# Second choice's one-hots and table products of the second layer's first routing, moved behind the first layer's last sums

## The edit

In the routing of the second layer's first group (layer 1, group 0) the last three of 17 steps are dropped: the two steps with the one-hots of the second choice, and the one in which TensorE makes the tables. VectorE makes those one-hots inside the sums of group 1 instead, the first half (with the tile products) before the third part's sums and the second half before the last normalisation. TensorE makes the tables behind its first two pieces of group 1's projections, VectorE turns them into indices behind its second round of choosing tokens, and GpSimd starts the first gathers at its third round. For both groups, the one-hots of the chosen tokens follow the tile steps of `0max` instead of preceding them. The tile steps are planned anew.

```diff
+def routing_steps(l, g):
+    return 14 if (l, g) == (1, 0) else ROUTING_STEPS[l]
...
     (0, 1): {
         "start": 1, "sum0": 2, "sum1": 1, "sum2": 2, "sum3": 1, "ln0": 1, "ln1": 2, "round1": 1, "round7": 2, "gates0": 1, "gates1": 1,
-        "0max": 1, "0pv": 1, "1max": 1, "1pT": 2, "1pv": 1, "sel": 1, "sel_max": 3, "routing0": 1, "routing1": 1, "routing2": 1,
-        "routing3": 2, "routing4": 3, "routing5": 1, "routing7": 1, "routing9": 1, "routing10": 1, "routing11": 4, "routing13": 2,
+        "0max": 2, "0pv": 1, "1max": 1, "1pT": 2, "1pv": 2, "sel": 1, "sel_max": 2, "0exp": 1, "round4": 1, "routing0": 2, "routing1": 1, "routing2": 2,
+        "routing3": 2, "routing4": 2, "routing5": 1, "routing7": 1, "routing8": 1, "routing9": 1,
     },
     (1, 0): {
-        "round1": 1, "round2": 1, "round3": 1, "round4": 1, "round5": 2, "gates0": 1, "gates1": 1, "0max": 1, "0pT": 1, "0pv": 1,
+        "round2": 1, "round3": 1, "round4": 2, "round5": 2, "gates0": 1, "gates1": 1, "0max": 1, "0pT": 1, "0pv": 1,
...
# GpSimd, layer1_attention
                 deviation(0, GT // 2, GT, LN_EPS)
-                if g == 1:
-                    first_tiles(1, 0)
                 tiles("ln1")
...
-                    tiles(*ATTENTION1[half * bb:half * (bb + 1)])
+                    for r, place in enumerate(ATTENTION1[half * bb:half * (bb + 1)], half * bb):
+                        if r == 2 and g == 1:
+                            first_tiles(1, 0)
+                        tiles(place)
...
# TensorE, layer1_attention
                 tiles("sum3", "ln0", "ln1")
-                if g == 1:
-                    pe.wait_ge(tables_done, GROUPS + 1)
                 transposed(0, GROUPS + g, 2, range(2, GT // 4))
...
                     for j in (2 * r, 2 * r + 1):
                         piece(j // 8, j % 8)
+                    if r == 0 and g == 1:
+                        pe.wait_ge(gate_done, tiles_before(1, 0))
+                        for choice in range(2):
+                            tables(1, 0, choice, 4)
                     tiles(f"round{r}")
...
# VectorE
-                elif k == (10, 16)[l] and (l, g) != (1, 0):
+                elif k == (10, 16)[l]:
                     tables(l, g, b + 3)
...
                     then(vec.match_replace(sel_rest[:], top8[:], of[:], LOWEST))
+                    if r == 1 and g == 1:
+                        tables(1, 0, 4)
                     tiles(f"round{r}")
...
                 maxima(0)
+                tiles("0max")
                 chosen_onehots()
-                tiles("0max")
...
                 variance(0, 0, half)
+                if g == 1:
+                    onehots(1, 1, 0)
                 combine(0, g, (2,))
...
                 variance(0, half, GT)
                 if g == 1:
-                    tables(1, 0, 3)
+                    onehots(1, 1, 1)
                 tiles("ln1")
```

More of the change, by code:

```diff
@@ L605, in _ @@
                     layer1_attention(g, tiles)
-                for k in range(ROUTING_STEPS[attention]):
+                for k in range(routing_steps(attention, g)):
                     if attention == 1 and g == 1 and k == 7:
```

## What the kernel has to compute

```python
x = x + attention0(layernorm(x))            # rotary embedding, softmax(q k / sqrt(128)) v wo
x = x + moe0(layernorm(x))                  # 8 experts of width 352, top 2, and a shared one of width 176
x = x + attention1(layernorm(x))            # compressed, chosen (top 64 tokens) and window branches, gated
x = x + moe1(layernorm(x))                  # 8 experts of width 512, top 2, weights by phi_routing

# the routing, layer 0
top_v, top_i = top_k(x @ gate_w, 2); top_p = softmax(top_v)
out = sum over e of combine[:, e] * (silu(x @ Wg[e]) * (x @ Wu[e])) @ Wd[e]
```

## Where the time went without the edit

| what | value |
| --- | --- |
| time, median of 3 runs | 936.66 us (935.88 to 936.68) |
| the profiled execution | 935.33 us, its span 932.9 us |
| TensorE (PE) busy in the span | 782.0 us, 84% |
| VectorE (DVE) busy | 527.7 us, 57% |
| ScalarE (ACT) busy | 339.9 us, 36% |
| GpSimd (POOL) busy | 406.1 us, 44% |
| stretch 570 to 584 us: PE busy, granted clock | 11.56 of 14 us, 0.88 |
| stretch 584 to 605 us: PE busy, granted clock | 2.50 of 21 us, 0.59 |
| stretch 605 to 645 us: PE busy, granted clock | 36.82 of 40 us, 0.91 |
| stretch 645 to 680 us: PE busy, granted clock | 28.76 of 35 us, 0.90 |
| a gather's landing on the chain of waits, at 543.8 us | 3.71 us |

### Profiler output for the unedited kernel

One profiled execution on the slowest core, in us unless ns is written; L12 is line 12 of the kernel. 1 busy time (PEld: TensorE's weight loads), 2 busy tenths in 40 slices (PEclk: granted clock), 3 DMA queues, 4 the chain that ended last, 5 costly groups with the idle time before them and its releaser, 6 DMA issues.

```text
span 932.9 us, 17564 instructions
## 1 busy us (share of the span) xinstructions
PE 782.0 (84%) x5680; PEld 685.7 (74%) x5681; DVE 527.7 (57%) x1520; ACT 339.9 (36%) x757; POOL 406.1 (44%) x407
## 2 busy tenths in 40 slices
PE   4999977998998799688978968289799899899990
PEld 2676745885878799576767867168799798899990
DVE  4556767744655644254954556876556556744443
ACT  2323523452344333233525434244364443112221
POOL 2102120014435464355435483346337656566652
PEclk9999999999999999978979999689899999999995
DMA  8000011002224554832214345504236665987755
GB/s 298 1 1 1 1 46 44 23 14 78 86 82 123 159 167 111 258 92 84 80 49 125 110 127 153 151 20 137 79 114 187 198 195 187 283 256 233 235 168 141
DMA packets 89820, 114.19 MB, mean 122 GB/s; under 512 B 10896, under 2 KB 64016, under 8 KB 89360
## 3 DMA queue, kind: packets, MB, share of 16 engines
q1 hardware_dynamic: 79760, 92.75, 32.9%
q0 software_dynamic: 9984, 20.47, 8.2%
HBM read 96.66 MB, written 16.52 MB: 121 GB/s over the span
## 4 chain that ended last, share of the span: by engine, by line
PE 60%; DVE 17%; DMA 7%; POOL 6%; ACT 5%; issue 4%; SPq 1%; DVEq 0%; ACTq 0%; POOLq 0%
PE PS L801 18%; PE PS L793 8%; PE PS L919 5%; PE PS L895 5%; PE PS L908 3%; PE PS L866 3%; PE PS L932 3%; POOL home L660 2%; PE PS L967 2%; DMA tile_x<-rows,token_at 2%; DMA normedT<-home 2%; POOL rstd L673 2%; POOL tile_x L642 2%; DMA home<-tile_y,home_at 2%; DVE X L1788 1%
## 5 line engine op out<-in xcount | busy, mean ns | idle before, releaser
L801 PE MATMUL PS<-tile_xT,weights_mem 128*128 128x128 f32 x2184 | 292.7, 280 | 24.4 <-ACT tile_xT L1205 11.3
L801 PEld LDWEIGHTS PS<-tile_xT,weights_mem 128*128 128x128 f32 x2184 | 273.3, 196 | 34.1 <-issue 18.5
L660 POOL DMA_INDIRECT home<-tile_y,home_at x156 | 157.8, 1012 | 247.7 <-ACT tile_y L1205 195.8
L642 POOL DMA_INDIRECT tile_x<-rows,token_at x156 | 155.2, 995 | 121.1 <-DVE home_at L1634 55.1
L793 PE MATMUL PS<-expert_mem,hidT 128*128 x1092 | 152.2, 280 | 3.0 <-issue 1.4
L1457 DVE TENSOR_TENSOR hidT<-act_g,PS 128x512 f32<-128x512 f32 (+1 forms) x140 | 87.1, 622 | 115.2 <-PE PS L801 86.3
L793 PEld LDWEIGHTS PS<-expert_mem,hidT 128*128 128x128 f32 x1092 | 135.8, 193 | 7.7 <-issue 6.4
L1216 ACT ACTIVATE act_g<-PS 128x512 f32<-128x512 f32 (+1 forms) x140 | 76.9, 549 | 174.2 <-PE PS L801 173.7
L1205 ACT ACTIVATE tile_y<-PS 128x128 f32<-128x128 f32 x117 | 32.5, 278 | 114.4 <-PE PS L793 111.8
L1205 ACT ACTIVATE attention_mem<-PS 128x512 f32<-128x512 f32 (+4 forms) x62 | 38.0, 622 | 88.0 <-PE PS L908 48.6
L919 PEld LDWEIGHTS PS<-attention_mem 128*128 128x128 f32 x512 | 61.8, 196 | 7.3 <-issue 5.4
(11 more groups left out here) (245 smaller groups left out, 1081.0 us busy)
## 6 DMA issues: line engine op xcount, KB each, us to landing
weights_mem<-in_wg SPq DMA_DIRECT2D x78, 256.0 KB
weights_mem<-in_wu SPq DMA_DIRECT2D x78, 256.0 KB
weights_mem<-in_wg SPq DMA_DIRECT2D x78, 176.0 KB
weights_mem<-in_wu SPq DMA_DIRECT2D x78, 176.0 KB
rows<-routed SPq DMA_DIRECT2D x4, 1024.0 KB, 6.3
normedT<-home SPq DMA_DIRECT2D x16, 256.0 KB, 4.2
routed<-home SPq DMA_DIRECT2D x16, 256.0 KB, 5.4
tile_x<-rows,token_at POOLq DMA_INDIRECT x156
```

The source lines that it names most:

```text
L642: pool.indirect_dma_start(tile_x[:, t % X_BUFS, :], None, rows[l][g], bass.IndirectOffsetOnAxis(ap=token_at[:, n % 2, t:t + 1], axis=0)).t ...
L660: pool.indirect_dma_start(home[l][g], bass.IndirectOffsetOnAxis(ap=home_at[:, n % 2, t:t + 1], axis=0), tile_y[:, t % Y_BUFS, :], None).th ...
L801: mm = nc.tensor.matmul(bank(tile_banks(alone, c % 2)[m], j * P, (j + 1) * P), weights_mem[:, c % W_BUFS, m, j * P:(j + 1) * P], tile_xT[: ...
```

## Timing with the edit

Slower: a run takes 1.2% more time than it did.

The changed kernel takes 945.49 us (median of 6 runs, 943.29 to 951.44) against 936.66 us before (median of 6, 931.72 to 937.28). The ratio is 1.0124, 95% interval 1.0097 to 1.0152: slower by 8.8 us by the medians and by some 11.6 us by the ratio. The profiled execution took 945.76 us, its span 943.9 us.

A forecast was written before the change was run, and what follows sets the result against it. Bound by a chain between engines: layer 0's results stored, loaded back, summed by VectorE while TensorE waits. Minus 1.5, plus 2.7, 2, 2 and 0.5, near plus 5.5 us; some absorbed, plus 3.5: 940.2 us, range 934.5 to 944.5.

The forecast's parts named there:

- the load would not come much earlier: Layer 0's results, loaded ahead of the sums: queued behind 2 MB of weights, sums starting at 590 to 593 against 593.2.
- the small gain of 1.5 us in the sum: Start of VectorE's sums: a gain of 0 to 3 us, entered in the total as minus 1.5.
- the one-hots in the sums would cost 2.7 us: VectorE's sums: 2.0 us of products and 1.3 us of one-hots against 0.66 us slack, normalised tiles about 2.7 us later.
- TensorE would pay 2 us for the table matmuls: The 32 table matmuls on TensorE: about 1.8 to 2.1 us in a busy stretch instead of idle time.
- 1 to 3.5 us for a late first tile: Late first gathers, needing some 4 to 5 us: the first tile stalls TensorE 1 to 3.5 us, entered as 2.
- A term put at nothing: Turning tables into indices on VectorE, behind the second round of choosing tokens: the prediction names no cost for it.
- the one-hots of the chosen tokens behind a tile cost some 0.5 us: One-hots of the chosen tokens, placed behind a tile: a cost of some 0.5 us.
- the first tile would be asked for at about 626: GpSimd's first gathers: they start only behind the second round of choosing tokens, at about 626 us.
- the later half hides in the wait for GpSimd: Later half of the one-hots moved into VectorE's sums: hidden in the wait for GpSimd, so no cost entered.
- some is absorbed later: After the summed terms, near plus 5.5 us: part of the loss is absorbed later, leaving plus 3.5.

The follow-up runs named there:

- the kernel with all three undone: Changed kernel, new plan kept: second choice's one-hots back ahead of the sums, tables and gathers early, router's weights behind the scores' bias; 942.56 us, ratio 1.0059.
- the first batch: The first four follow-up experiments; the kernel before, unchanged, was run again beside them: median 934.37 us (928.21 to 939.47, 13 runs).

## Looking back

### Why the prediction was wrong

The forecast was 940.2 us with a range of 934.5 to 944.5; the kernel took 945.49, 8.8 us above the 936.66 of before where 3.5 were forecast; the ratio's 1.0124 is three times the forecast loss. The direction and much of the mechanism held, the size did not.

The main cause of the loss: the change took work out of waits that hid it and put it into the one chain that runs from the first layer's last sums to the second layer's chosen tokens. From the first sum to the copy of the chosen columns, with which the choice of tokens ends, VectorE's part of that chain took 76.58 us instead of 66.76. With the moved one-hots and the tables with the first gathers put back into waits, and the router's weights put behind the instruction that feeds the scores, it took 67.04 us, and the kernel's ratio fell from 1.0124 to 1.0059: about half of the loss is shown to be theirs. With the moves made but the old plan of tile steps kept, the ratio was 1.0125, and with the new plan alone 1.0031 (0.9996 to 1.0066): the moves carry the larger part of the loss. Two small parts that stood in both kernels with the moves, the later place of the one-hots of the chosen tokens and one tile step moved to a later round, were never measured alone. Not all is accounted for. Of the 9.5 us that came back up to the chosen columns only 5.6 were left at the end of the span. In that trace TensorE's next 20 matmuls ran at the lower clock (5.34 us against 3.08 before), as they did in the trace of the new plan alone (5.43 us).

- That the load would not come much earlier: right, and the small gain of 1.5 us in the sum was still too kind. The logits came 4.75 us later (forecast 4 to 6), the weights were asked for at 581.83 us (forecast 582), and the results queued behind them took 5.4 us to land instead of 3.8. The sums started 0.3 us later than before.
- That the one-hots in the sums would cost 2.7 us: 3.3 us between first sum and normalisation, and 3.5 us came back in the kernel with all three undone. Right in kind, a little small.
- That TensorE would pay 2 us for the table matmuls and 1 to 3.5 us for a late first tile: 1.2 us and 2.05 us, 3.25 where the sum had 4. The wait lies in its range. The matmuls were priced from rows before that ran at a granted clock of 0.50 (0.89 and 1.22 us); in the busy stretch the clock was 1.00.
- A term put at nothing: VectorE turns the tables into indices in eight instructions, which before ran ahead of a wait (608.99 to 610.48 us) and now stand between two rounds of choosing tokens, for 1.5 us. From the first round to the chosen columns 3.5 us were lost, and VectorE's times split them: 1.5 us more of busy time (33.42 against 31.88 us) and 1.9 us more of idle time (11.08 against 9.14 us), most of it in waits for TensorE's and ScalarE's part of the tiles.
- That the one-hots of the chosen tokens behind a tile cost some 0.5 us: TensorE waited 3.60 us for them instead of 3.00, behind the chosen columns. In the first group, 190 us earlier and with the old plan of tile steps kept, the same wait grew from 3.70 to 4.14 us. Right in size.
- That the first tile would be asked for at about 626: GpSimd's first gather was at 632.5 us, since all ahead of it had slipped by some 6.6 us. The wait it caused was sized rightly for another reason, that TensorE had slipped as well.
- The step that failed first: "the later half hides in the wait for GpSimd". The half of the one-hots did hide, but what follows that half did not keep its length. From the normalisation to the scores' bias 2.3 us were lost, and 0.8 us more up to the first round of choosing. Two things did this. GpSimd, freed of four gathers, began its 4.5 us sum at 615.65 us, and VectorE's two instructions for the router's weights, at 615.80, took 4.72 us instead of 0.49 and ended 0.3 us behind that sum; before, they had run at 613.01, and the sum at 616.33. And TensorE's clock fell to 1.2 GHz, so its 16 matmuls took 3.78 us instead of 2.05. With the table matmuls early, these matmuls ran in 2.05 us and VectorE's long instructions still held TensorE for 3.35 us; with the weights moved away, VectorE waited 6.27 us for TensorE at its lower clock. Either is enough to delay the scores; neither was in the sum. That the long instructions come of the moves is shown, as they took 0.49 us again once they stood elsewhere. That the lower clock does is not: with the new plan alone, and none of the moves, the same 16 matmuls took 3.55 us. The Trainium skill, page "SBUF — State Buffer", section "SBUF: two separate sides", states that a VectorE operation with two SBUF inputs and a GpSimd operation that reads SBUF exclude each other for a whole instruction; by that rule, the trace agrees, 4.72 us against a sum of 4.53.
- The second step that failed: "some is absorbed later", which took 2 us off. The changed kernel was 10.1 us behind at the chosen columns, 10.5 at the next logits and 11.0 at the end. Nothing was absorbed.

The sum as measured in the profiled executions: 0.3 for the sums' start, 3.3 for the one-hots, 3.1 for the lower clock and the long instructions up to the first round, and 3.5 from there to the chosen columns, together 10.1 us; the chosen columns stand at 670.07 against 659.94. The prediction's own terms add up to 5.7 us (it wrote 5.5), before it took 2 off.

That these costs are not additive one at a time is shown too. With only the one-hots put back, the first normalisation came 3.4 us sooner and the ratio stayed at 1.0139 (1.0074 to 1.0204). With only the tables and gathers early, the stretch from the first sum to the chosen columns was 3.1 us shorter and the ratio 1.0125 (1.0061 to 1.0188). The router's weights alone moved away gave 1.0158 (1.0132 to 1.0183).

### What to carry to other kernels

Before work is moved out of a wait, ask what ends that wait: here a load that was asked for behind 2 MB of weights, so an emptier VectorE only waited longer (6.36 us instead of 1.18). Price the place it goes to by what follows on the chain, on all engines: a freed engine starts its next large instruction earlier, and what that runs beside can grow: here two instructions of 0.49 us took 4.72. When a slow stretch has several causes side by side, undo them together as well as alone, as each alone may show nothing.

### What the runs showed of the hardware

- Two VectorE TENSOR_TENSOR instructions of 128x128 float32 with both inputs in SBUF took 4.72 us beside a GpSimd TENSOR_TENSOR of 4.53 us, and 0.49 us alone; the profile counts the delay as busy time and shows no wait. In the kernel before, a MAX8 with its one input ran beside the same GpSimd sum (616.33 to 620.90 us) in its usual 1.22 us.
- The granted clock is not the same in each execution of the same schedule. At 613 to 615 us it was 1.00 in the changed kernel and 0.50 in the one with the weights moved, whose programs differ only behind that point (the second runs some 0.6 us later). Over 13 runs of the kernel before beside the first batch the time went from 928.21 us at a mean granted clock of 0.956 to 939.47 us at 0.946, with 937.87 at 0.940. The Trainium skill, page "TensorE: Matmul & The Clock Gate", section "What's actually happening", states that 1.2 GHz is the default and activity of the engine releases the higher level; by that rule, the trace agrees, as in the changed kernel the clock was 0.50 from 593 to 611 us, of which TensorE stood idle until 607.41, and 1.00 from 613 us.
